# A new order of work in a batched two-branch cross-attention: image probabilities first, scores two pairs ahead, shift rows before the last loads

## Chip, cores and metric

The kernel runs on one core of a Trainium2 chip, in one launch. The metric is the device time of that launch in microseconds; lower is better. TensorE does matrix products and transposes, VectorE, ScalarE and GpSimd do elementwise work, and SyncE issues every DMA. Each engine takes its instructions in the order written; semaphores tie the engines together.

## What is computed

Eight batches of 256 queries with 320 channels attend, in 20 heads of 16 dimensions, to 112 text keys and, in a second softmax, to 8 image keys under a mask made of boxes. Cut to what matters:

```python
q = split_heads(x @ w_q)                                  # 8 x 20 x 256 x 16
out_text = sdpa(q, split_heads(text @ w_k), split_heads(text @ w_v))
out_ip = merge_heads(sdpa(q, split_heads(ip @ w_k_ip), split_heads(ip @ w_v_ip), mask=mask_ip))
out = (merge_heads(out_text) + out_ip) @ w_out + b_out + x
```

## The kernel before

**Precision.** Products of float32 are made of three products of a high and a low half: ScalarE writes the high half out of PSUM (the helpers `high_...`), VectorE the rest (`low_...`), and `three` (L387) multiplies. So each such tile is handed from TensorE to ScalarE to VectorE and back.

**Stages.** A prologue makes all keys and values. Then one step for each batch b (`every_step`, L235); in it, with c = b + 1:

- `score_a(c, k, n)` (L451) computes scores of the next batch with queries as rows, for query half n % 2 and head group n // 2 (4 heads), n = 0 to 9, into two PSUM banks. VectorE's `read_a` (L937) takes the row maxima and, in a second instruction, the image scores out of each bank; `score_a` of n waits for the read of n - 2.
- `transpose_max(c)` (L464) turns the maxima, `high_shift` and `low_shift` split them, and SyncE's `shifts` (L287) puts them by DMA below the queries, so that the next step's scores come out shifted.
- `score_b(b, k, p)` (L478), p = 0 to 9, computes shifted scores of a pair of heads with keys as rows; its first call waits for the shift rows. ScalarE's `probabilities` (L764) takes the exponential. `text_out` (L503) multiplies by values and a column of ones in three parts, `copy_text` (L779) takes the result out, `queries_first` (L526) turns it, and VectorE's `all_heads` (L1007) divides by the sums.
- The image branch: `image_max` (VectorE), `image_shift` (GpSimd, tile `ipd`), `image_exp` (ScalarE, tile `ipe`), `image_sum` (VectorE), `image_norm` (GpSimd, tile `ipp`), all for c in step b. In the next step `transpose_ip` (L489) turns `ipp` into the two banks `spare`, and `high_ip` (L771) and `low_ip` (L970) split it into the one tile `pip`.
- `outputs(b-1)` (L555) adds the text result of the batch before and its image part (from `pip`) in PSUM; `high_out` and `low_out` split this, `project_out(b-1, t)` (L567) multiplies by w_out, `add_residual` (L999) adds x and bias, `store` writes.
- `project_q(b+3)` (L423) projects the queries of three batches on, into `spare`; it needs `split_x(b+3)` of ScalarE (L719) and of GpSimd (L1103). `high_q` and `low_q` split them; SyncE writes them to DRAM and reads them back in another layout.

**What orders the work.** The order of each engine is written by hand in a function `step` (TensorE L581, ScalarE L799, VectorE L1011, GpSimd L1142, SyncE L306) and, for the last batch, `last_step`. `both(p, n)` (L587) is one `score_a` of the next batch and one `score_b` of this one. SyncE's loads of keys and queries for batch b + 2 come in two parts, pairs of heads below and from EARLY (L224): part 0 after b_ready says that EARLY pairs of batch b have been scored, part 1 after all ten. `score_a` waits for part 0 at n = 0 and for part 1 at n = EARLY (L453).

Waits that the steps of the prediction touch:

```python
high_ip(b):      act.wait_ge(o_ready, 2 * b)          # L774
transpose_ip(b): pe.wait_ge(ipp_done, b + 1)          # L490
                 pe.wait_ge(ql_done, 2 * (b + 3))     # L492
```

`o_ready` is raised twice by each `outputs`, `ql_done` once by each of the two parts of `low_q`.

Of the kernel before, what the change touches and what calls it, by code (L numbers as in the profile page):

```python
# [33 lines left out]
PAIRS = H // 2  # L34
QT = S // P
# [4 lines left out]
GROUPS = H // GROUP  # L40
# [45 lines left out]
def build(nc, xT, x, ctxT, ctx_ipT, bbox, wq, wk, wv, wk_ip, wv_ip, w_out, b_out, consts, out):  # L86
    ctx = ExitStack()
    with ctx:
# [132 lines left out]
        wvip_h, wvip_l = (w[:, :, 0:D] for w in (wkip_h, wkip_l))  # L221


        EARLY = 6  # L224
        pair_parts = (slice(0, EARLY), slice(EARLY, PAIRS))

        def exists(b):
# [16 lines left out]
        def _(sp):  # L244
# [61 lines left out]
            def step(b, k):  # L306
                if exists(b - 1) and exists(b + 3):
                    load_x(b + 3)
                residual(b)
                if exists(b + 2):  # L310
                    store_queries(b + 2, k)
                    sp.wait_ge(b_ready, PAIRS * b + EARLY)
                    for blk in range(3):
                        keys(b + 2, k, blk, 0)
                    queries(b + 2, k, 0)
                    sp.wait_ge(b_ready, PAIRS * (b + 1))
                    keys(b + 2, k, 0, 1)
                    keys(b + 2, k, 1, 1)
                if exists(b + 1):
                    shifts(b + 1, 1 - k)  # L320
                if exists(b + 2):
                    queries(b + 2, k, 1)
                    keys(b + 2, k, 2, 1)
                if exists(b - 1):
                    store(b - 1)

# [59 lines left out]
        def _(pe):  # L386
# [194 lines left out]
            def step(b, k):  # L581
                c = b + 1
                if not exists(c):
                    last_step(b, k)
                    return

                def both(p, n):  # L587
                    b_free(b, p)
                    score_a(c, 1 - k, n)
                    score_b(b, k, p)  # L590

                score_a(c, 1 - k, 0)
                score_a(c, 1 - k, 1)
                score_b(b, k, 0)
                score_b(b, k, 1)
                if exists(b - 1):
                    outputs(b - 1)
                score_a(c, 1 - k, 2)
                transpose_ip(b)
                both(2, 3)  # L600
                if exists(b - 1):
                    pe.wait_ge(pil_done, 2 * (b + 1))
                    project_out(b - 1, 0)
                both(3, 4)
                both(4, 5)
                if exists(b - 1) and exists(b + 3):
                    project_out(b - 1, 1)
                both(5, 6)
                text_out(b, 0)
                both(6, 7)  # L610
                both(7, 8)
                both(8, 9)
                if exists(b + 3):
                    text_out(b, 1)
                score_b(b, k, 9)
                transpose_max(c)
                if exists(b + 3):
                    if exists(b - 1):
                        pe.wait_ge(y_done, QT * b)
                    else:  # L620
                        pe.wait_ge(pil_done, 2)
                    project_q(b + 3)
                else:
                    text_out(b, 1)
                    project_out(b - 1, 1)
                text_out(b, 2)
                queries_first(b)

            def last_step(b, k):
                w = GROUP * TW  # L630
                for p in range(4):
                    score_b(b, k, p)
                outputs(b - 1)
                pe.wait_ge(y_done, QT * (b - 1))
                transpose_ip(b)
                score_b(b, k, 4)
                score_b(b, k, 5)
                pe.wait_ge(pil_done, 2 * (b + 1))
                project_out(b - 1, 0)
                score_b(b, k, 6)  # L640
                score_b(b, k, 7)
                text_out(b, 0)
                project_out(b - 1, 1)
                score_b(b, k, 8)
                score_b(b, k, 9)
                text_out(b, 1)

                rows_at = (a_bank[0], a_bank[1], b_bank[1])
                outs_at = (t_bank[0], t_bank[1], a_bank[0])

                def chunk_rows(n):
                    pe.wait_ge(t_copied, 3 * b + n + 1)
                    for t in range(QT):
                        for g in range(2 * n, min(2 * n + 2, GROUPS)):
                            at = 2 * w * t + w * (g % 2)
                            mm = rows_first(rows_at[n], at, t, g)
                    mm.then_inc(tq_ready, 1)

                def chunk_outputs(n):
                    pe.wait_ge(onq_done, b + n + 1)  # L660
                    for t in range(QT):
                        heads_first(outs_at[n][:, t * P:(t + 1) * P], t, n, start=t == 0)
                    image_out(outs_at[n][:, 0:S], n).then_inc(o_ready, 1)

                chunk_rows(0)
                text_out(b, 2, at=b_bank[0])
                chunk_rows(1)
                image_ready(b)
                chunk_outputs(0)
                chunk_rows(2)  # L670
                chunk_outputs(1)
                pe.wait_ge(y_done, QT * b)
                project_out(b, 0, [0], each=True)
                project_out(b, 1, [0], each=True)
                chunk_outputs(2)
                for j in (1, 2):
                    for t in range(QT):
                        project_out(b, t, [j], each=True)
# [20 lines left out]
            transpose_max(0)  # L699
            pe.wait_ge(ql_done, 4)  # L700
            project_q(2)
            pe.wait_ge(va_done, B)
            pe.wait_ge(low, len(splits))
            pe.wait_ge(ones_set, 4)
# [4 lines left out]
        def _(act):  # L709
# [89 lines left out]
            def step(b, k):  # L799
                c = b + 1  # L800
                if not exists(c):
                    last_step(b, k)
                    return
                probabilities(b, 0)
                probabilities(b, 1)
                if exists(b - 1):
                    high_out(b - 1)
                high_ip(b)
                probabilities(b, 2)
                probabilities(b, 3)  # L810
                if exists(b + 3):
                    act.wait_ge(q_ready, 2 * (b + 3))
                    split_x(b + 3)
                for p in range(4, 7):
                    probabilities(b, p)
                copy_text(b, 0)
                for p in range(7, PAIRS):
                    probabilities(b, p)
                high_shift(c)
                copy_text(b, 1)  # L820
                image_exp(c)
                if exists(b + 3):
                    high_q(b + 3, 0)
                copy_text(b, 2)
                if exists(b + 3):
                    high_q(b + 3, 1)

            def last_step(b, k):
                for p in range(3):
                    probabilities(b, p)  # L830
                high_out(b - 1)
                probabilities(b, 3)
                high_ip(b)
                for p in range(4, 8):
                    probabilities(b, p)
                copy_text(b, 0)
# [44 lines left out]
        def _(dve):  # L881
# [129 lines left out]
            def step(b, k):  # L1011
                c = b + 1
                if not exists(c):
                    last_step(b, k)
                    return
                read_a(c, 0)
                if exists(b + 2):
                    low_q(b + 2, 1)
                read_a(c, 1)
                if exists(b - 1):  # L1020
                    low_out(b - 1)
                read_a(c, 2)
                low_ip(b)
                read_a(c, 3)
                read_a(c, 4)
                if exists(b - 1):
                    add_residual(b - 1, 0)
                read_a(c, 5)
                if exists(b - 1) and exists(b + 3):
                    add_residual(b - 1, 1)  # L1030
                for n in range(6, 2 * GROUPS):
                    read_a(c, n)
                image_max(c)
                low_shift(c)
                image_sum(c)
                if exists(b + 3):
                    low_q(b + 3, 0)
                elif exists(b - 1):
                    add_residual(b - 1, 1)
                all_heads(b)  # L1040

            def last_step(b, k):
                low_out(b - 1)
                low_ip(b)
                add_residual(b - 1, 0)
                add_residual(b - 1, 1)

# [40 lines left out]
            low_shift(0)  # L1088
            image_sum(0)
            low_q(2, 0)  # L1090
            every_step(dve, step)


# [116 lines left out]
```

## Time and profile before

| | us |
|---|---|
| median of 2 timed runs | 237.73 (237.29 to 238.16) |
| profiled execution, its own time | 234.78 |
| its span | 233.0 |
| PE busy | 187.3 (80%) |
| DVE busy | 137.8 (59%) |
| ACT busy | 109.0 (47%) |
| POOL busy | 65.8 (28%) |
| mean granted TensorE clock | 0.934 of full |

The profile calls TensorE PE (its weight loads PEld), VectorE DVE, ScalarE ACT, GpSimd POOL and SyncE's queue SPq. Busy times are shares of one profiled execution; ends of matmuls are modelled and records overlap, so what work costs on TensorE is read from the start of one record to the start of the next. Many helpers share a line (L389 all three-way products, L882 all subtractions of VectorE), so a row is told apart by its tile.

### The profile page before, as it was taken

The page shows a single profiled execution, that of the slowest core. Times are in us where ns is not written, and L with a number is a line of the kernel's source. Part 1 is how long each engine was busy: PE and PEld are TensorE (multiplying, and loading weights), DVE is VectorE, ACT ScalarE, POOL GpSimd, SP SyncE. Part 2 cuts the span into 40 slices and gives each one's busy share as a digit, 9 for nine tenths or more (in the row PEclk, how much of TensorE's full clock was granted, in tenths as well). Part 3 has the DMA queues.
Part 4 walks back from the last instruction along what each step waited for, and adds up shares of the span by engine and source line. Part 5 has one row for each costly group of instructions (what it writes and reads, how often), then busy time and mean ns, then how long its engine had stood idle before and what let it go on. Part 6 is the DMA issues. An engine that isn't in the chain of part 4 may idle for free.

```text
span 233.0 us, 4034 instructions
## 1 busy us (share of the span) xinstructions
PE 187.3 (80%) x1416; PEld 158.6 (68%) x1416; DVE 137.8 (59%) x318; ACT 109.0 (47%) x218; POOL 65.8 (28%) x65
## 2 busy tenths in 40 slices
PE   0799999894848827899789869968996896999794
PEld 0699999793845616777677766868676656777563
DVE  0679797355268034684875768385658758454442
ACT  4563582223256221375546338552654645364640
POOL 9013052001307050065028106500932054015120
PEclk9999799999799955799999999997999999589999
DMA  6989245979588665526937492484377175003011
GB/s 228 392 284 315 93 133 141 234 182 266 114 272 202 185 159 163 190 49 147 275 105 158 122 295 50 129 248 151 100 159 245 44 172 157 1 2 118 3 56 56
DMA packets 35267, 37.26 MB, mean 160 GB/s; under 512 B 11184, under 2 KB 32432, under 8 KB 35120
## 3 DMA queue, kind: packets, MB, share of 16 engines
q1 hardware_dynamic: 35248, 37.01, 54.9%
q8 instruction: 11, 0.18, 0.4%
q14 instruction: 8, 0.07, 0.1%
HBM read 25.22 MB, written 11.45 MB: 157 GB/s over the span
## 4 chain that ended last, share of the span: by engine, by line
PE 43%; SPq 19%; DMA 16%; DVE 11%; ACT 6%; issue 4%; DVEq 0%; ACTq 0%
PE spare L389 13%; SPq L268 11%; DMA q_dram<-q_l 7%; PE t_banks L515 5%; PE b_bank L484 5%; SPq L284 4%; PE t_banks L389 4%; PE a_bank L458 3%; PE a_bank L389 3%; DVE pip L882 3%; DVE ctx_hl L882 3%; PE b_bank L389 3%; PE t_banks L542 3%; DMA key_w<-shift 2%; DMA qs<-shift 2%
## 5 line engine op out<-in xcount | busy, mean ns | idle before, releaser
L768 ACT ACTIVATE raw<-b_bank 112x512 f32<-112x512 f32 x76 | 43.3, 600 | 57.2 <-PE b_bank L484 56.9
L945 DVE TENSOR_REDUCE negmax<-a_bank 128x4 f32<-128x448 f32 x80 | 49.7, 622 | 22.3 <-PE a_bank L458 21.2
L1096 POOL TENSOR_TENSOR x_l<-x_raw,x_h 128x768 fp32r<-128x768 f32 x8 | 16.0, 1995 | 92.5 <-ACT x_h L722 92.5
L389 PE MATMUL spare<-wo_h,ctx_hl 128*128 128x320 f32 x80 | 21.4, 336 | 12.8 <-DVE pip L882 12.7
L389 PEld LDWEIGHTS spare<-wo_h,ctx_hl 128*128 128x128 f32 x80 | 14.4, 196 | 16.0 <-DVE pip L882 14.3
L515 PE MATMUL t_banks<-raw,vt 112*32 112x256 f32 x312 | 22.5, 399 | 1.3 <-ACT raw L768 1.3
L484 PE MATMUL b_bank<-qs,ks 100*112 100x256 f32 x80 | 17.2, 307 | 3.4 <-DMA qs<-shift 3.2
L458 PE MATMUL a_bank<-key_w 96*128 96x240 f32 x80 | 18.1, 318 | 2.1 <-DVE ips L948 1.5
L389 PE MATMUL spare<-x_l,wq_h 128*128 128x256 f32 x72 | 19.6, 287 | 0.0
L458 PE MATMUL a_bank<-ks,qs 96*128 96x240 f32 x80 | 16.6, 307 | 3.2 <-DMA qs<-q_dram 2.3
L458 PEld LDWEIGHTS a_bank<-key_w 96*128 96x128 f32 x80 | 13.5, 212 | 5.5 <-ACT raw L768 4.6
L389 PE MATMUL spare<-x_h,wq_h 128*128 128x256 f32 x48 | 14.4, 301 | 2.9 <-POOL x_l L1096 2.9
L458 PEld LDWEIGHTS a_bank<-ks,qs 96*128 96x128 f32 x80 | 12.7, 203 | 5.9 <-ACT raw L768 3.0
L484 PE MATMUL b_bank<-key_w 100*112 100x256 f32 x72 | 14.8, 302 | 1.9 <-DMA key_w<-shift 1.7
L484 PEld LDWEIGHTS b_bank<-qs,ks 100*112 100x112 f32 x80 | 12.5, 195 | 5.5 <-DMA qs<-shift 3.8
L1139 POOL TENSOR_TENSOR xb<-late,bias 128x640 f32<-128x640 f32 x8 | 12.4, 1552 | 12.8 <-DMA late<-x 6.9
L389 PE MATMUL spare<-wo_l,ctx_hl 128*128 128x320 f32 x48 | 15.4, 322 | 0.0
L788 ACT COPY late<-t_banks 128x512 f32<-128x512 f32 (+1 forms) x23 | 11.9, 517 | 7.0 <-PE t_banks L515 7.0
L523 PE MATMUL t_banks<-con,late 128*128 128x128 f32 x70 | 10.8, 296 | 4.8 <-ACT late L788 4.8
L948 DVE TENSOR_TENSOR ips<-a_bank,mask 128x32 f32<-128x32 f32 x80 | 14.4, 181 | 0.0
L389 PEld LDWEIGHTS spare<-x_l,wq_h 128*128 128x128 f32 x72 | 14.3, 199 | 0.0
L882 DVE TENSOR_TENSOR ctx_hl<-t_banks,ctx_hl 128x512 fp32r<-128x512 f32 (+2 forms) x16 | 8.6, 539 | 9.6 <-ACT ctx_hl L795 9.1
(131 smaller groups left out, 413.6 us busy)
## 6 DMA issues: line engine op xcount, KB each, us to landing
x_raw<-xT SPq DMA_DIRECT2D x8, 384.0 KB, 4.1
q_dram<-q_h SPq DMA_DIRECT2D x8, 384.0 KB, 4.6
q_dram<-q_l SPq DMA_DIRECT2D x8, 384.0 KB, 5.1
late<-x SPq DMA_DIRECT2D x8, 320.0 KB, 4.1
qs<-q_dram SPq DMA_DIRECT2D x12, 192.0 KB, 3.4
key_w<-q_dram SPq DMA_DIRECT2D x12, 192.0 KB, 3.4
out<-late SPq DMA_DIRECT2D x7, 320.0 KB, 2.6
raw<-ctxT SPq DMA_DIRECT2D x4, 448.0 KB, 6.2
```

The source lines that it names most:

```text
L268: sp.dma_start(ks[k][r:r + DH, pairs, ab, :].bitcast(F32), k_dram[blk % 2, pairs, ab, :, c, :].rearrange("p d n -> d p n")).then_inc(ks_in ...
L389: mm = pe.matmul(out_ap, lhsT, rhs, start=start and n == 0, stop=stop and n == len(products) - 1, **more)
L458: mm = pe.matmul(a_bank[n % 2][:, 2 * KEYS * p:2 * KEYS * (p + 1)], qs[k][0:STACK, 2 * g + p, t * P:(t + 1) * P], ks[k][0:STACK, 2 * g + p ...
L484: mm = pe.matmul(banks[p % len(banks)][0:TEXT, S * ab:S * ab + S], ks[k][0:STACK + SHIFT, p, ab, 0:TEXT], qs[k][0:STACK + SHIFT, p, :], st ...
L515: mm = pe.matmul(bk[32 * j:32 * j + 32, S * (g % 2):S * (g % 2) + S], vt[:, b, h * VW:h * VW + 32], probs[:, h // 2, S * (h % 2):S * (h % ...
L768: nc.scalar.activation(probs[:, p, :], b_banks(b)[p % len(b_banks(b))][0:TEXT, :], ACT.Exp, scale=SCALE).then_inc(p_done, 1)
L788: copy(tsb[:, 2 * part:2 * part + n, :], src[:, 0:S * n].rearrange("p (g n) -> p g n", g=n)).then_inc(t_copied, 1)
L882: sub = lambda o, a, b: nc.vector.tensor_tensor(o, a, b, ALU.subtract)
L945: nc.vector.tensor_reduce(negmax[:, t, :, 2 * g:2 * g + 2].rearrange("p a q -> p q a"), s[:, :, 0:TEXT].rearrange("p (q a) n -> p q a n", ...
L948: nc.vector.tensor_tensor(ips[:, t, heads, :], s[:, :, TEXT:KEYS], mask[:, t, c, :].unsqueeze(1).to_broadcast([P, GROUP, IP]), ALU.add).th ...
L1096: sub = lambda o, a, b: nc.gpsimd.tensor_tensor(o, a, b, ALU.subtract)
L1139: nc.gpsimd.tensor_tensor(xb[:], x_res[:], bias[:].unsqueeze(1).to_broadcast([P, QT, D]), ALU.add).then_inc(xb_done, 1)
```

## The change

- SyncE: EARLY is 4 in place of 6; the shift rows are issued right after the loads of part 0, then come the queries and all six key loads of part 1.
- TensorE: a step begins with `transpose_ip(b)`; `both` runs from (0, 2) to (7, 9), that is, score_a two ahead of score_b; score_a 0 and 1 of the batch after the next one stand behind the query projection at the step's end (and once in the prologue).
- ScalarE: `high_ip(b)` stands first; `split_x(b+3)` stands behind `copy_text(b, 0)`, after probability 4, in place of behind probability 3.
- VectorE: `low_ip(b)` stands first; read_a 0 and 1 of the batch after the next one and the second part of `low_q(b+3)` stand between its first part and `all_heads(b)`.

```diff
--- before.py
+++ after.py
@@ -221,7 +221,7 @@
         wvip_h, wvip_l = (w[:, :, 0:D] for w in (wkip_h, wkip_l))
 
 
-        EARLY = 6
+        EARLY = 4
         pair_parts = (slice(0, EARLY), slice(EARLY, PAIRS))
 
         def exists(b):
@@ -313,14 +313,13 @@
                     for blk in range(3):
                         keys(b + 2, k, blk, 0)
                     queries(b + 2, k, 0)
-                    sp.wait_ge(b_ready, PAIRS * (b + 1))
-                    keys(b + 2, k, 0, 1)
-                    keys(b + 2, k, 1, 1)
                 if exists(b + 1):
                     shifts(b + 1, 1 - k)
                 if exists(b + 2):
+                    sp.wait_ge(b_ready, PAIRS * (b + 1))
                     queries(b + 2, k, 1)
-                    keys(b + 2, k, 2, 1)
+                    for blk in range(3):
+                        keys(b + 2, k, blk, 1)
                 if exists(b - 1):
                     store(b - 1)
 
@@ -589,29 +588,26 @@
                     score_a(c, 1 - k, n)
                     score_b(b, k, p)
 
-                score_a(c, 1 - k, 0)
-                score_a(c, 1 - k, 1)
-                score_b(b, k, 0)
-                score_b(b, k, 1)
+                transpose_ip(b)
+                both(0, 2)
+                both(1, 3)
                 if exists(b - 1):
                     outputs(b - 1)
-                score_a(c, 1 - k, 2)
-                transpose_ip(b)
-                both(2, 3)
+                both(2, 4)
+                both(3, 5)
                 if exists(b - 1):
                     pe.wait_ge(pil_done, 2 * (b + 1))
                     project_out(b - 1, 0)
-                both(3, 4)
-                both(4, 5)
+                both(4, 6)
+                text_out(b, 0)
+                both(5, 7)
                 if exists(b - 1) and exists(b + 3):
                     project_out(b - 1, 1)
-                both(5, 6)
-                text_out(b, 0)
-                both(6, 7)
-                both(7, 8)
-                both(8, 9)
+                both(6, 8)
+                both(7, 9)
                 if exists(b + 3):
                     text_out(b, 1)
+                score_b(b, k, 8)
                 score_b(b, k, 9)
                 transpose_max(c)
                 if exists(b + 3):
@@ -623,16 +619,18 @@
                 else:
                     text_out(b, 1)
                     project_out(b - 1, 1)
+                if exists(c + 1):
+                    score_a(c + 1, k, 0)
+                    score_a(c + 1, k, 1)
                 text_out(b, 2)
                 queries_first(b)
 
             def last_step(b, k):
                 w = GROUP * TW
+                transpose_ip(b)
                 for p in range(4):
                     score_b(b, k, p)
                 outputs(b - 1)
-                pe.wait_ge(y_done, QT * (b - 1))
-                transpose_ip(b)
                 score_b(b, k, 4)
                 score_b(b, k, 5)
                 pe.wait_ge(pil_done, 2 * (b + 1))
@@ -699,6 +697,8 @@
             transpose_max(0)
             pe.wait_ge(ql_done, 4)
             project_q(2)
+            score_a(1, 1, 0)
+            score_a(1, 1, 1)
             pe.wait_ge(va_done, B)
             pe.wait_ge(low, len(splits))
             pe.wait_ge(ones_set, 4)
@@ -801,20 +801,17 @@
                 if not exists(c):
                     last_step(b, k)
                     return
+                high_ip(b)
                 probabilities(b, 0)
                 probabilities(b, 1)
                 if exists(b - 1):
                     high_out(b - 1)
-                high_ip(b)
-                probabilities(b, 2)
-                probabilities(b, 3)
-                if exists(b + 3):
-                    act.wait_ge(q_ready, 2 * (b + 3))
-                    split_x(b + 3)
-                for p in range(4, 7):
+                for p in range(2, 5):
                     probabilities(b, p)
                 copy_text(b, 0)
-                for p in range(7, PAIRS):
+                if exists(b + 3):
+                    split_x(b + 3)
+                for p in range(5, PAIRS):
                     probabilities(b, p)
                 high_shift(c)
                 copy_text(b, 1)
@@ -826,11 +823,11 @@
                     high_q(b + 3, 1)
 
             def last_step(b, k):
+                high_ip(b)
                 for p in range(3):
                     probabilities(b, p)
                 high_out(b - 1)
                 probabilities(b, 3)
-                high_ip(b)
                 for p in range(4, 8):
                     probabilities(b, p)
                 copy_text(b, 0)
@@ -1013,23 +1010,21 @@
                 if not exists(c):
                     last_step(b, k)
                     return
-                read_a(c, 0)
-                if exists(b + 2):
-                    low_q(b + 2, 1)
-                read_a(c, 1)
+                low_ip(b)
+                read_a(c, 2)
+                read_a(c, 3)
                 if exists(b - 1):
                     low_out(b - 1)
-                read_a(c, 2)
-                low_ip(b)
-                read_a(c, 3)
                 read_a(c, 4)
+                read_a(c, 5)
+                read_a(c, 6)
                 if exists(b - 1):
                     add_residual(b - 1, 0)
-                read_a(c, 5)
+                read_a(c, 7)
                 if exists(b - 1) and exists(b + 3):
                     add_residual(b - 1, 1)
-                for n in range(6, 2 * GROUPS):
-                    read_a(c, n)
+                read_a(c, 8)
+                read_a(c, 9)
                 image_max(c)
                 low_shift(c)
                 image_sum(c)
@@ -1037,11 +1032,16 @@
                     low_q(b + 3, 0)
                 elif exists(b - 1):
                     add_residual(b - 1, 1)
+                if exists(c + 1):
+                    read_a(c + 1, 0)
+                    read_a(c + 1, 1)
+                if exists(b + 3):
+                    low_q(b + 3, 1)
                 all_heads(b)
 
             def last_step(b, k):
+                low_ip(b)
                 low_out(b - 1)
-                low_ip(b)
                 add_residual(b - 1, 0)
                 add_residual(b - 1, 1)
 
@@ -1088,6 +1088,9 @@
             low_shift(0)
             image_sum(0)
             low_q(2, 0)
+            low_q(2, 1)
+            read_a(1, 0)
+            read_a(1, 1)
             every_step(dve, step)
```

## Rows read from the trace of the kernel before

**Rows 1.** The chain that ended last, in order of time: start us, us, what
```profile
97.25 1.44 PE spare L389 x8
...
157.97 2.50 PE spare L389 x8
...
179.55 1.44 PE spare L389 x8
...
217.65 1.44 PE spare L389 x8
```

**Rows 2.** Waits of PE from 130.9 to 151.1: us in total, times, longest
```profile
PE spare L389 <- DVE pip L882: 2.1, 1, 2.1
...
PE b_bank L484 <- DMA key_w<-shift: 0.7, 1, 0.7
```

**Rows 3.** Timeline of step 3, front: start us, us, engine line op out<-in
```profile
132.82 1.08 ACT L768 ACTIVATE raw<-b_bank 112x512 f32<-112x512 f32 x2 [2.31 <-PE b_bank L484]
...
132.86 0.82 PE L542 MATMUL t_banks<-con,late 128*128 128x128 f32 x6
...
134.11 0.28 PE L389 MATMUL t_banks<-pip,vip_l 128*64 128x256 f32 x1
...
134.45 0.82 PE L498 MATMUL spare<-con,ipp 128*64 128x128 f32 x6
...
134.81 1.14 DVE L882 TENSOR_TENSOR ctx_hl<-t_banks,ctx_hl 128x512 fp32r<-128x512 f32 x2 [0.76 <-ACT ctx_hl L795]
...
135.09 0.58 ACT L775 CAST pip<-spare 64x512 fp32r<-64x512 f32 x1
...
136.74 1.02 DVE L882 TENSOR_TENSOR pip<-spare,pip 64x512 fp32r<-64x512 f32 x2
...
137.78 0.63 DVE L945 TENSOR_REDUCE negmax<-a_bank 128x4 f32<-128x448 f32 x1
...
138.32 0.18 DVE L948 TENSOR_TENSOR ips<-a_bank,mask 128x32 f32<-128x32 f32 x1
...
139.07 0.39 PE L458 MATMUL a_bank<-ks,qs 96*128 96x240 f32 x2
...
139.54 0.39 PE L458 MATMUL a_bank<-ks,qs 96*128 96x240 f32 x2
```

**Rows 4.** Timeline of step 3, ScalarE, GpSimd and VectorE in its second half
```profile
140.23 0.61 ACT L721 CAST x_h<-x_raw 128x512 fp32r<-128x512 f32 x1
...
140.85 0.40 ACT L722 CAST x_h<-x_raw 64x256 fp32r<-64x256 f32 x1
...
141.33 1.83 POOL L1096 TENSOR_TENSOR x_l<-x_raw,x_h 128x768 fp32r<-128x768 f32 x1 [11.41 <-ACT x_h L722]
...
147.18 0.75 POOL L1123 TENSOR_TENSOR ipd<-ips,ipm 128x320 f32<-128x320 f32 x1
...
148.00 0.47 ACT L762 ACTIVATE ipe<-ipd 128x320 f32<-128x320 f32 x1
...
149.35 0.66 DVE L882 TENSOR_TENSOR q_l<-spare,q_h 128x512 fp32r<-128x512 f32 x1
...
153.35 0.41 DVE L882 TENSOR_TENSOR q_l<-spare,q_h 128x256 fp32r<-128x256 f32 x1
```

**Rows 5.** Timeline of step 3, its end, with SyncE's issues
```profile
141.73 1.07 PE L515 MATMUL t_banks<-raw,vt 112*32 112x256 f32 x16
...
146.84 2.32 SPq L268 DMA_DIRECT2D key_w<-k_dram  x4
...
149.20 1.28 SPq L290 DMA_DIRECT2D qs<-shift  x2
...
150.06 1.44 PE L523 MATMUL t_banks<-con,late 128*128 128x128 f32 x10
```

**Rows 6.** Timeline at the start of step 1, TensorE
```profile
88.05 1.21 PE L458 MATMUL a_bank<-ks,qs 96*128 96x240 f32 x4 [1.20 <-DMA qs<-q_dram]
```

**Rows 7.** Windows in step 4: us, busy time by engine, granted clock, DMA
```profile
158.00:160.00 2.00, 2.00 (x7) 2.00 (x8) 0.67 (x2) 0.00 (x0) 0.00 (x0) 0.50 0.81 285
```

## Prediction

> **What bounds the kernel now.** I read the chain that ended last first. The output projection (`project_out`, L389) of each batch lies on it [rows 1], so its start is a clock mark of the loop: from 97.25 to 157.97 there are three periods, 20.24 us each; the fourth is 21.58; the two after it, in which no queries are projected, take 38.10 together. Then I asked the waits of TensorE over one period, from 130.9 to 151.1 [rows 2]: 2.1 us until VectorE has the low half of the image probabilities (`low_ip`) and 0.7 until the shift rows have landed. Then the timeline of that step for durations and for the distance of one record to the next [rows 3 to 5]. The reader is to see that no engine is full: TensorE has 15.9 us of work in a period (transposes 0.58, ten pairs of scores 4.6, `outputs` 1.4, two output projections 2.5, two and a half `text_out` 2.6, `queries_first` 1.2, `transpose_max` 0.14, query projection 2.9, each the distance from its first record to the next kind's) and stands in short waits for 4.3; what counts is the order in which four engines hand work to each other. So I lay the new order out from 0, where TensorE begins `transpose_ip(b)`, in a step 1 to 4, with the distances of these rows.
>
> **Front of the step.** Six transposes take 0.58 (134.45 to the next record), a pair of scores 0.46 (139.07 to 139.54) [rows 3]. So both(0,2), both(1,3) end at 0.58 + 0.92 = 1.5, and `outputs(b-1)` takes 134.11 + 0.28 - 132.86 = 1.53, to 3.05. `high_ip(b)`, now ahead of everything on ScalarE, waits for `o_ready` of 2b, which is the end of `outputs(b-1)`, because that reads the one buffer `pip`. It can't use the early transposes: it starts at 3.1, its first half lands at 3.65. Queued behind it on ScalarE are probabilities 0 and 1 (two in 1.08) and `high_out(b-1)`: they start at 3.8, and the first half of `on_h` (0.58 like that of `pip`) is there at 5.4. On VectorE `low_ip` waits with it, and read_a 2 and 3 stand behind it: 3.7 + 1.04 + 0.72 = 5.45 for the first (its second record ends 0.72 after the first began), 6.1 for the second (0.64 from one to the next, as a read overlaps the end of the one before), then the first half of `low_out` (0.69 of the 1.14) to 6.75. TensorE waits for a bank at score_a 4 from 3.05 to 5.5, and starts `project_out` at 6.8. Before, from the step's first scores (130.9, where the window of [rows 2] begins) to `project_out` it was 137.81 - 130.9 = 6.9, with a pair of scores less done. So the 2.1 us wait isn't removed: 2.5 us stand at score_a 4 in its place, 0.8 us of score work is done in it that came later, and 0.46 (score_a 0, 1) went to the end of the step before.
>
> The Trainium skill, TensorE: Matmul & The Clock Gate, section "Architectural detail: the array is 16× 32×32, not 1× 128×128", says that ScalarE and VectorE keep strictly to the order of their queue. This speaks against putting a late wait first; if the work behind could pass it, `high_out` and read_a would be done first and `project_out` would start about 1.4 us sooner, which over four periods takes 5.6 off the sum. The trace agrees so far as it shows each of these engines only in the order written.
>
> **Middle and the hidden chain.** `project_out` 6.8 to 8.05 (137.81 to 139.07), both(4,6) to 8.5, `text_out` 0 to 9.55 (1.07 [rows 5]). ScalarE then copies it (0.58 for 512 columns as at 135.09, the next instruction some 0.1 before the end) and only now splits x: 10.05 to 11.1 (1.02) [rows 4]. In the kernel before the split followed probability 3. GpSimd starts `x_l` at 11.15, and from there to the end of `ipd` it is one unbroken run: 141.33 to 147.93, 6.6 us [rows 4]. So `ipd` is done at 17.75, exp at 18.3, and the low half of the queries begins 149.35 - 148.00 = 1.35 after exp began, at 19.2. New behind it on VectorE are read_a(c+1, 0) and (1), 0.57 + 2 x 0.64, then `low_q` part 1 (0.41): done at 21.45. The next `transpose_ip` waits for just that (`ql_done`), as it writes the same bank.
>
> TensorE is earlier. both(5,7), `project_out` 1 and both(6,8) end at 11.6. Probability 5 starts behind the split at 11.1 and ends at 11.7 (0.6; 0.54 for each that follows), so both(7,9) ends at 12.2 and `text_out` 1 waits for probability 7 until 13.05; with it and two score_b, `transpose_max` is at 14.5. 0.14 and 2.9 of query projection, 0.46 of the two new score_a, 0.57 of `text_out` 2 and 1.4 for `queries_first` [rows 5] end at 19.95. It then stands 1.5 us. The shift rows leave SyncE at about 16 in place of behind four key loads, so the 0.7 us wait goes [rows 2, 5]: covered by 1.5 us of another wait. **The period becomes 21.5**, by 15.9 of work and 5.6 of waits.
>
> SyncE: 2 shift DMAs, then 3 query and 6 key loads, 0.45 each, are out by 21.2 and landed by 23.7 (a last load at some 2.5); score_a 4 wants them at 21.5 + 5.5 = 27. Nothing for it, with 3.3 us to spare. If these were the bound, it would be up to 1 us a step.
>
> **Steps 5 and 6** have no query projection and no split. The same laying out gives `transpose_max` at 12.4, `text_out` 1 and `project_out` 1 (1.0 + 1.2), 0.46, 0.57, 1.2: 16.9, and 16.45 without the two new score_a. Bounds: 16 (all work, no waits but the 2.5) to 18.
>
> **Step 0 and the way into step 1.** score_a of batch 2 waits for its queries until 88.05 [rows 6] in both orders; it now comes with `text_out` 2 and `queries_first` behind it, where these were done before. With TensorE at 1.2 GHz there (two score_a in 1.21, nearly twice the usual) these cost some 2.9, transposes 1.2; the loads are smaller (4 pairs for 6, about 0.7 sooner) and the shifts 1.9 sooner. The mark at 97.25 goes to 98.7: +1.4, between -1 and +3. **The last step** has the marks in the same places (`project_out` at 6.65, then 15.35 to the end as in 217.65 to 233.0): 0, between -1 and +1.5.
>
> **The clock.** In [rows 7] the granted clock is 0.50 (1.2 GHz) right after the wait of step 4, where TensorE had stood still since the scores before it; the fourth period is 1.4 longer than its like for it. It fell once more in step 6, which is 1.7 longer than step 5 (38.10 = 18.2 + 19.9). My layout is at full clock; I put two such falls in again, at 1.7 each: a slow `project_out` (2.50 for 1.43 [rows 1]) and part of `text_out` lie on the path. The wait is no shorter than before, so no fewer.
>
> **Sum.** Step 0/1 +1.4; four periods 4 x 21.5 - 82.3 = +3.7; steps 5, 6: 33.35 - 38.10 = -4.75; clock 2 x 1.7 = +3.4; last 0. Together +3.75 on a span of 233.0, whose execution took 234.78. The median of the two timed runs is 237.73, 2.95 above it; I add to the median: **241.5 us**, 1.6% more.
>
> **Rivals.**
> - *The clock falls in most steps.* TensorE now does only 0.9 us of work between 3.05 and 6.8, where before it stood for 2.1 and worked on both sides. If it falls in five places and not two: 3 x 1.7 = +5.1, 246.6 us. From the third fall on the result is slower by over 2%. For it: longer idle time, and a second wait of 1.5 at the step's end. Against: of the five such waits in steps 2 to 6 three left the clock alone.
> - *The GpSimd chain doesn't set the end of the step.* If `ipd` comes 1.5 us sooner than I have it, the period is TensorE's own, 19.95: 4 x 1.55 = 6.2 less, 235.3 us; if the clock then also stays up it is 231.9. For it: steps 5 and 6 show what the order is worth without the chain. Against: 6.6 us without a gap [rows 4], and the split is behind `text_out` 0 in the written order.
> - *Late loads.* Part one is now 6 pairs and wanted at score_a 4 instead of 6. 1 us in five steps on top: 246; it needs landings of 6 us and more, which a busy queue could give.
> - *The change does nothing*: the waits only trade places, 237.7. I count it with the second.
>
> **Chances.** Forecast (238.5 to 244) 0.40; clock 0.25; no GpSimd bound 0.25; late loads 0.10. Faster by over 2% (below 233.0) is half the second rival, 0.12; slower (above 242.5) the clock, half the loads and a third of the forecast, 0.44; within 2% 0.44. Two per cent is about what a measurement of this kernel tells from no change. Range 233.5 to 247.5: the forecast, most of the second rival and of the first.
>
> **What would show it.** Right: in a step of the changed kernel TensorE waits about 2.5 us at L458 (score_a 4) for VectorE or ScalarE, hardly for the shift rows, and about 1.5 us at L498 for `q_l`; `ipd` starts over 3 us after `transpose_max`; `x_l` follows `text_out` 0; marks 21.5 apart in steps 1 to 4 and about 17 apart after. Wrong: marks at 20 or less, no wait at L498, `ipe` early, or DMA waits at score_a 4.

## The result and the profile after

The changed kernel takes 247.29 us (median of 11 runs, 243.83 to 250.10), the kernel before 236.45 (10 runs, 233.08 to 238.31). The ratio is 1.048, 95% interval 1.041 to 1.056: slower by 4.8%, where 1.6% was forecast. The profiled execution has a span of 245.2 us against 233.0, so 12.2 us are to be accounted for. Each ratio in this document compares the runs that the TensorE clock disturbed least, so it can differ from the quotient of the medians, and it is missing where too few such runs were taken.

The same seven marks as in [rows 1], the first record of each `project_out(b-1, 0)`, from the timeline of TensorE of the changed kernel (start us, us, engine, line, operation). L388 there is L389 of before.

```profile
99.72 0.60 PE L388 MATMUL spare<-wo_h,ctx_hl 128*128 128x320 f32 x1
...
123.03 0.39 PE L388 MATMUL spare<-wo_h,ctx_hl 128*128 128x320 f32 x1
...
146.41 0.38 PE L388 MATMUL spare<-wo_h,ctx_hl 128*128 128x320 f32 x1
...
168.43 0.47 PE L388 MATMUL spare<-wo_h,ctx_hl 128*128 128x320 f32 x1
...
191.53 0.39 PE L388 MATMUL spare<-wo_h,ctx_hl 128*128 128x320 f32 x1
...
211.00 0.39 PE L388 MATMUL spare<-wo_h,ctx_hl 128*128 128x320 f32 x1
...
228.42 0.38 PE L388 MATMUL spare<-wo_h,ctx_hl 128*128 128x320 f32 x1 [1.28 <-DVE ctx_hl L879]
```

The first mark is 2.5 us later than before. The four periods that follow take 91.8 us against 82.3: 23.3, 23.4, 22.0, 23.1. The two after them take 36.9 against 38.1, and from the last mark to the end it is 16.8 against 15.35. So 2.5 + 9.5 - 1.2 + 1.4 = 12.2.

The waits of TensorE in one step, 139.4 to 161.3, the counterpart of [rows 2] (waiting engine, tile, line, what it waited for: us, times, longest):

```profile
PE a_bank L457 <- DVE ips L945: 2.6, 1, 2.6
PE spare L497 <- DVE q_l L879: 1.2, 1, 1.2
PE t_banks L514 <- ACT raw L768: 0.7, 1, 0.7
```

The wait for `pip` and that for the shift rows are gone, and a longer one at score_a 4 and one at `transpose_ip` have come. How the first arises is in the timeline of this step, the counterpart of [rows 3]:

```profile
139.45 0.82 PE L497 MATMUL spare<-con,ipp 128*64 128x128 f32 x6 [1.16 <-DVE q_l L879]
...
142.28 0.28 PE L388 MATMUL t_banks<-pip,vip_l 128*64 128x256 f32 x1
142.66 0.58 ACT L775 CAST pip<-spare 64x512 fp32r<-64x512 f32 x1 [5.02 <-PE t_banks L388]
...
143.27 1.01 DVE L879 TENSOR_TENSOR pip<-spare,pip 64x512 fp32r<-64x512 f32 x2 [2.79 <-ACT pip L775]
143.40 1.08 ACT L768 ACTIVATE raw<-b_bank 112x512 f32<-112x512 f32 x2
144.31 0.63 DVE L942 TENSOR_REDUCE negmax<-a_bank 128x4 f32<-128x448 f32 x1
...
145.18 0.46 PE L457 MATMUL a_bank<-ks,qs 96*128 96x240 f32 x2 [2.62 <-DVE ips L945]
```

The transposes are issued at 139.45, but ScalarE's copy of them starts at 142.66, behind the last product of `outputs`: an idle ScalarE for 5.0 us with two probabilities behind it, an idle VectorE for 2.8 with read_a 2 (144.31) behind it, and a TensorE that gets its bank back at 145.18.

The second half of the same step, the counterpart of [rows 4]:

```profile
149.38 0.59 ACT L788 COPY late<-t_banks 128x512 f32<-128x512 f32 x1 [0.43 <-PE t_banks L514]
...
149.86 0.62 ACT L721 CAST x_h<-x_raw 128x512 fp32r<-128x512 f32 x1
...
150.98 1.82 POOL L1099 TENSOR_TENSOR x_l<-x_raw,x_h 128x768 fp32r<-128x768 f32 x1 [12.98 <-ACT x_h L722]
...
156.84 0.74 POOL L1126 TENSOR_TENSOR ipd<-ips,ipm 128x320 f32<-128x320 f32 x1
...
157.61 0.47 ACT L762 ACTIVATE ipe<-ipd 128x320 f32<-128x320 f32 x1 [1.29 <-POOL ipd L1126]
...
158.96 0.63 DVE L879 TENSOR_TENSOR q_l<-spare,q_h 128x512 fp32r<-128x512 f32 x1
...
160.76 0.41 DVE L879 TENSOR_TENSOR q_l<-spare,q_h 128x256 fp32r<-128x256 f32 x1
161.32 0.82 PE L497 MATMUL spare<-con,ipp 128*64 128x128 f32 x6 [1.17 <-DVE q_l L879]
```

From `x_l` to the end of `ipd` it is 6.6 us again (150.98 to 157.58); from there the chain runs through exp, the sums, `low_q`, two reads and `low_q` to the next `transpose_ip`. The step from 139.45 to 161.32 takes 21.9 us.

Windows of step 4 of the changed kernel, as in [rows 7] (us, busy time of PE, PEld, DVE, ACT, POOL, granted clock, DMA share, GB/s):

```profile
166.00:168.00 2.00, 0.94 (x7) 0.86 (x7) 1.97 (x6) 1.30 (x4) 0.00 (x0) 0.99 1.01 357
168.00:170.00 2.00, 2.00 (x10) 2.00 (x9) 1.91 (x6) 0.99 (x2) 0.00 (x0) 0.50 0.15 40
170.00:172.00 2.00, 2.00 (x19) 1.63 (x22) 0.78 (x3) 0.41 (x1) 0.00 (x0) 0.66 0.32 65
```

The granted clock is down to 0.50, 1.2 GHz, right behind the long wait; such a stretch is called a fall of the clock below. It happens in steps 1, 2, 4 and 5 and once in the last step; steps 3 and 6 are spared, and the period from step 3 on is the one of 22.0.

### The profile page after: what moved, and what is told of

It is laid out like the page before. It is cut to its first block, busy times and chain, and to the rows that moved or that the text cites. A ratio compares the mean times of both kernels' runs of the same rounds, so it can differ in the third digit from the quotient of the medians.

```text
span 245.2 us, 4039 instructions
## 1 busy us (share of the span) xinstructions
PE 193.0 (79%) x1416; PEld 162.2 (66%) x1416; DVE 136.4 (56%) x318; ACT 109.4 (45%) x218; POOL 65.8 (27%) x65
## 4 chain that ended last, share of the span: by engine, by line
PE 31%; issue 31%; POOL 13%; DVE 7%; SPq 7%; ACT 6%; DMA 3%; DVEq 0%; POOLq 0%; ACTq 0%
PE spare L388 9%; SPq L268 5%; POOL x_l L1099 4%; PE t_banks L514 4%; PE t_banks L388 3%; PE a_bank L388 3%; PE a_bank L457 3%; POOL xb L1142 3%; PE b_bank L388 2%; PE b_bank L483 2%; ACT raw L768 2%; DMA x_raw<-xT 2%; DMA raw<-ctxT 2%; POOL vip_h L1118 2%; POOL ipd L1126 1%
## 5 line engine op out<-in xcount | busy, mean ns | idle before, releaser
L514 PE MATMUL t_banks<-raw,vt 112*32 112x256 f32 x312 | 24.7, 432 | 3.4 <-ACT raw L768 3.4
L388 PE MATMUL spare<-wo_h,ctx_hl 128*128 128x320 f32 x80 | 23.0, 357 | 1.4 <-DVE ctx_hl L879 1.3
L388 PE MATMUL spare<-x_l,wq_h 128*128 128x256 f32 x72 | 21.1, 305 | 0.0
L775 ACT CAST pip<-spare 64x512 fp32r<-64x512 f32 x8 | 4.6, 578 | 34.2 <-PE t_banks L388 33.0
L388 PE MATMUL spare<-x_h,wq_h 128*128 128x256 f32 x48 | 15.4, 320 | 4.8 <-POOL x_l L1099 4.8
L388 PEld LDWEIGHTS spare<-wo_h,ctx_hl 128*128 128x128 f32 x80 | 15.7, 214 | 4.1 <-issue 3.6
L879 DVE TENSOR_TENSOR pip<-spare,pip 64x512 fp32r<-64x512 f32 (+1 forms) x16 | 8.1, 546 | 18.5 <-ACT pip L775 18.4
L388 PE MATMUL spare<-wo_l,ctx_hl 128*128 128x320 f32 x48 | 16.6, 347 | 0.0
L514 PEld LDWEIGHTS t_banks<-raw,vt 112*32 112x32 f32 x312 | 8.5, 120 | 11.6 <-ACT raw L768 5.0
L1142 POOL TENSOR_TENSOR xb<-late,bias 128x640 f32<-128x640 f32 x8 | 12.5, 1558 | 13.0 <-DVE late L1002 8.4
L388 PEld LDWEIGHTS spare<-x_l,wq_h 128*128 128x128 f32 x72 | 15.6, 216 | 0.0
L388 PE MATMUL spare<-x_h,wq_l 128*128 128x256 f32 x48 | 14.7, 305 | 0.0
```

Of the source, the lines that this page charges most:

```text
L388: mm = pe.matmul(out_ap, lhsT, rhs, start=start and n == 0, stop=stop and n == len(products) - 1, **more)
L514: mm = pe.matmul(bk[32 * j:32 * j + 32, S * (g % 2):S * (g % 2) + S], vt[:, b, h * VW:h * VW + 32], probs[:, h // 2, S * (h % 2):S * (h % ...
L879: sub = lambda o, a, b: nc.vector.tensor_tensor(o, a, b, ALU.subtract)
L1142: nc.gpsimd.tensor_tensor(xb[:], x_res[:], bias[:].unsqueeze(1).to_broadcast([P, QT, D]), ALU.add).then_inc(xb_done, 1)
```

## The experiments

**The one tile `pip`.** The first question was whether the head-of-queue wait explains the time. A second tile takes what makes `high_ip` wait away.

```diff
-        pip = sb("pip", [P, XC, S], F32R)
+        pips = [sb(f"pip{n}", [P, XC, S], F32R) for n in range(2)]
...
             def high_ip(b):
-                if b:
-                    act.wait_ge(o_ready, 2 * b)
+                if b > 1:
+                    act.wait_ge(o_ready, 2 * (b - 1))
+                pip = pips[b % 2]
```

(`low_ip` and `image_out` take `pips[b % 2]` as well.)

> The changed kernel with two tiles pip, one for even and one for odd batches, so that high_ip(b) waits for the outputs of two batches before and not for outputs(b-1). Theory (the one tile holds up ScalarE and VectorE at the head of their queues): high_ip starts within 1 us of transpose_ip, the 2.6 us wait of TensorE at score_a 4 falls below 0.7, project_out starts 1.5 to 2.3 us sooner in each step, the split of x with it, and the run is 8 to 16 us shorter than the changed kernel (ratio to before 0.97 to 1.01). Rival (the order of the queues is harmless, the clock alone costs the time): under 3 us shorter, ratio 1.035 or more.

Measured: 222.28 us (4 runs), ratio to before 0.957 (0.942 to 0.971). That is 25.0 us less than the changed kernel and more than the theory gave. Its timeline in the same place, and four of its marks:

```profile
133.62 0.82 PE L497 MATMUL spare<-con,ipp 128*64 128x128 f32 x6 [1.29 <-DVE q_l L880]
...
134.25 0.58 ACT L776 CAST pip<-spare 64x512 fp32r<-64x512 f32 x1 [2.58 <-PE spare L497]
...
134.86 1.02 DVE L880 TENSOR_TENSOR pip<-spare,pip 64x512 fp32r<-64x512 f32 x2 [0.22 <-ACT pip L776]
...
136.45 0.28 PE L388 MATMUL t_banks<-pip,vip_l 128*64 128x256 f32 x1
...
136.78 0.46 PE L457 MATMUL a_bank<-ks,qs 96*128 96x240 f32 x2
...
118.69 0.38 PE L388 MATMUL spare<-wo_h,ctx_hl 128*128 128x320 f32 x1
...
138.00 0.39 PE L388 MATMUL spare<-wo_h,ctx_hl 128*128 128x320 f32 x1
...
157.31 0.39 PE L388 MATMUL spare<-wo_h,ctx_hl 128*128 128x320 f32 x1
...
176.62 0.38 PE L388 MATMUL spare<-wo_h,ctx_hl 128*128 128x320 f32 x1
```

`high_ip` starts 0.6 us after the transposes begin, and score_a 4 follows `outputs` with no wait. The period is 19.3 us each time, 2.6 to 2.7 us under the undisturbed one of the changed kernel, and there is no fall of the clock from step 2 on until the last half microsecond of the run. `project_out` starts 4.4 us into the step and not 7.0.

**Is the second tile worth anything by itself?** The same edit in the kernel before.

> The kernel before with two tiles pip and nothing else. There high_ip stands behind high_out, which waits for the same outputs, so the second tile frees nothing. Theory (the gain of e1 is the changed order, which needs the second tile): ratio 0.995 to 1.005. Rival (the second tile is worth something by itself): ratio 0.98 or less.

Measured: 236.41 us (10 runs), ratio 1.002 (0.996 to 1.009). The gain needs the changed order; the changed order needs the tile.

**Who is late, the image work or what stands behind it?** One tile as in the change, but the image work goes two places back.

```diff
-                high_ip(b)
                 probabilities(b, 0)
                 probabilities(b, 1)
+                high_ip(b)
...
-                low_ip(b)
                 read_a(c, 2)
                 read_a(c, 3)
+                low_ip(b)
```

> The changed kernel with its one tile pip, but high_ip behind probabilities 0 and 1 on ScalarE and low_ip behind read_a 2 and 3 on VectorE. Theory (not the image work is late, it is what stands behind it in two queues that is late): the wait at score_a 4 goes, project_out starts 1.2 to 1.6 us sooner in each step, no falls of the clock for want of a 2.6 us wait, 10 to 14 us less than the changed kernel, ratio to before 0.985 to 1.01. Rival (the late start of the image split itself holds project_out, whatever stands behind it): ratio 1.03 or more.

Measured: 234.37 us (10 runs), ratio 1.003 (0.996 to 1.009), 12.9 us less than the changed kernel with the work and the tile unchanged.

```profile
133.38 0.82 PE L497 MATMUL spare<-con,ipp 128*64 128x128 f32 x6 [1.19 <-DVE q_l L879]
...
134.69 1.08 ACT L768 ACTIVATE raw<-b_bank 112x512 f32<-112x512 f32 x2 [3.16 <-PE b_bank L483]
...
136.32 0.39 PE L457 MATMUL a_bank<-ks,qs 96*128 96x240 f32 x2
...
136.58 0.58 ACT L775 CAST pip<-spare 64x512 fp32r<-64x512 f32 x1 [0.80 <-PE t_banks L388]
...
139.07 0.38 PE L388 MATMUL spare<-wo_h,ctx_hl 128*128 128x320 f32 x1 [1.67 <-DVE ctx_hl L879]
```

`high_ip` still starts 3.2 us into the step, as in the changed kernel, but score_a 4 no longer waits and `project_out` starts at 5.7 and not at 7.0. The period is 20.6 us where the clock holds. So the wait costs by what is queued behind it; the run moves both queues at once and does not tell which of the two matters more. One point of the expectation failed: the clock still fell, in step 3 of the profiled execution and once more near its end; TensorE waits 1.7 us in one piece here. The Trainium skill, TensorE: Matmul & The Clock Gate, section "Architectural detail: the array is 16× 32×32, not 1× 128×128", says that ScalarE and VectorE keep strictly to the order of their queue. These two runs agree: in the changed kernel probability 0 starts at 143.40, behind `high_ip` at 142.66 and 3.95 us into the step, here at 134.69, 1.3 us into it.

**The clock.** Products of no use fill the long wait; nothing else changes.

```diff
+                if exists(b + 2):
+                    for n in range(6):
+                        pe.matmul(spare[1][96:P, D:D + 192], vt[:, b, 0:32], con[0:TEXT, 0:192], start=True, stop=True,
+                                  skip_group_check=True)
```

> The changed kernel with six matrix products of no use behind each outputs(b-1) (32 rows of an unused part of a bank, 192 columns, some 0.3 us each), in the 2.6 us in which TensorE stands still. Theory (falls of the clock cost 1.2 to 1.7 us each, and there are five): no half-clock stretch in steps 2 to 6, marks 22.0 us apart in steps 2 to 4, 5 to 8 us shorter, ratio to before 1.015 to 1.03. Rival (the longer chain alone costs the time): no gain, ratio 1.045 to 1.055.

Measured: 240.95 us (4 runs), ratio 1.038 (1.023 to 1.052), 6.3 us less than the changed kernel although there is more work. The gain is of the size expected, but the ratio lies between what the theory and what the rival named, and its interval overlaps that of the changed kernel (1.041 to 1.056). So the marks carry this reading, not the times:

```profile
124.54 0.38 PE L388 MATMUL spare<-wo_h,ctx_hl 128*128 128x320 f32 x1
...
146.40 0.38 PE L388 MATMUL spare<-wo_h,ctx_hl 128*128 128x320 f32 x1
...
168.25 0.39 PE L388 MATMUL spare<-wo_h,ctx_hl 128*128 128x320 f32 x1
...
190.12 0.38 PE L388 MATMUL spare<-wo_h,ctx_hl 128*128 128x320 f32 x1
```

They are 21.9 us apart, each time, and the windows around them show the clock at full. The two periods after them take 35.4 us. So 21.9 and 35.4 are the lengths of the chain, and what the changed kernel has over them is the clock: 1.4, 1.5, 0.2, 1.2 and 1.5 us, 5.85 together. In the last step, which has no such products, the clock still falls (226.6 to 229.7). The same in the kernel before, with five products ahead of its 2.1 us wait:

> The kernel before with five matrix products of no use (192 columns, some 0.3 us each) ahead of its 2.1 us wait for the low half of the image probabilities. Theory (two falls of the clock, 1.4 and 1.7 us, and they come with that wait): no fall in steps 2 to 6, ratio 0.98 to 0.995, and less spread of the times. Rival (the clock costs nothing on the path): ratio 1.0 to 1.005.

Measured: 232.43 us (10 runs, 230.53 to 235.00) beside 235.77 of the kernel before (20 runs, 231.10 to 240.85): the median is 1.4% lower and the spread smaller (standard deviation 1.4 against 2.4 us). The ratio is 0.998 (0.991 to 1.004), between what the theory and what the rival named; by it nothing is shown. In its profiled execution the granted clock stays at full from step 2 on.

**The chain behind the split.** `split_x` goes from behind `copy_text(b, 0)` to right behind `high_out(b-1)`.

> The changed kernel with split_x(b+3) ahead of probability 2 on ScalarE, right behind high_out(b-1), in place of behind copy_text(b, 0). Theory (the GpSimd chain behind the late split sets the end of the step): x_l starts some 4 us sooner in a step, the wait at transpose_ip for q_l goes and that of text_out 1 for probability 7 too, steps 1 to 4 get 1.2 to 2 us shorter each, together 5 to 8 us (ratio to before 1.015 to 1.03). Rival (clock alone): within 1.5 us of the changed kernel. Second rival (the front of the step is what counts, and probability 2 is now 1 us late): no gain, or up to 2 us longer.

Measured: 241.96 us (4 runs, 233.99 to 243.51; no ratio), 5.3 us less than the changed kernel. The period without a fall is 20.4 us (marks at 142.46, 162.89), and the wait at `transpose_ip` is 0.4 us in the whole run where it was 5.3. `x_l` starts 7.2 us into the step (142.73 against 135.51) in place of 11.5. The theory holds; the chain was worth 1.4 us a step, 21.9 less 20.4. One point of it failed: `text_out` 1 still waits 0.7 us a step for a probability. In two steps ScalarE already waits for x to land, by 1.1 and 0.3 us.

**The two reads in front of `low_q`.**

```diff
-                if exists(c + 1):
-                    read_a(c + 1, 0)
-                    read_a(c + 1, 1)
                 if exists(b + 3):
                     low_q(b + 3, 1)
+                if exists(c + 1):
+                    read_a(c + 1, 0)
+                    read_a(c + 1, 1)
                 all_heads(b)
```

> The changed kernel with the second part of low_q ahead of read_a(c+1, 0) and (1) on VectorE. If the two reads in front of low_q cost what transpose_ip waits (1.2 us), steps 1 to 4 get 1.2 us shorter, 5 us in all. My own count: all_heads still ends at the same moment and outputs(b-1) wait for it, so only 0.2 to 0.4 us a step can be had, 1 to 2 us in all, ratio to before 1.04.

Measured: 246.30 us (5 runs), ratio 1.049 (1.029 to 1.069). The shortest period is 21.5 (marks at 145.38, 166.88) in place of the 21.9 of the chain, so 0.4 us, the upper end of my own count, and too little for the median to show. The wait at `transpose_ip` goes from 5.3 to 0.5 us in the run, and one for `all_heads` (1.9 us in all) takes part of its place.

**SyncE's part alone**, in the kernel before:

> The kernel before with the SyncE part of the change alone: EARLY 4, the shift rows ahead of all part 1 loads, queries ahead of keys. Theory (this part is harmless and takes away the 0.7 us wait for the shift rows): steps 1 to 5 get 0.3 to 0.7 us shorter, 2 to 3 us in all, ratio 0.985 to 1.0; score_a 4 does not wait for a DMA. Rival (late loads): a DMA wait at score_a 4 in each step, ratio over 1.01.

Measured: 233.50 us (4 runs), ratio 0.984 (0.968 to 1.000): at the edge of what can be told. From step 1 on TensorE has no DMA wait at all; where the clock holds, the shift rows are issued 13.1 us into the step (168.07 against 155.00) and not 14.75 (149.20 against 134.45 in the kernel before). But the steps get only 0.1 to 0.2 us shorter (marks at 96.48, 116.60, 136.74) and not 0.3 to 0.7: a wait of 0.5 us for `all_heads` stands in the place of the one for the DMA. In the changed kernel TensorE waits for a DMA only in step 0 (4.3 us, for the queries of batch 2), so this part is not where the time went. With two tiles pip, where steps are shorter, a load of part 1 is late once, by 1.1 us.

**Looking for a better version.** All three edits together (two tiles, the split right behind `high_out`, `low_q` first):

> The changed kernel with two tiles pip, the split of x right behind high_out, and the second part of low_q ahead of the two reads. With two tiles alone the period is 19.3 us, of which 1.3 are the wait at transpose_ip for q_l. Theory (what is left is the GpSimd chain behind the split): x_l starts 3 to 4 us sooner, the wait at transpose_ip falls below 0.3, the period goes to 17.8 to 18.4, 4 to 6 us in all, ratio to before 0.93 to 0.945. Rival (another chain is hardly shorter): ratio 0.95 to 0.96, as with two tiles alone.

Measured: 228.54 us (4 runs, 223.48 to 231.12; no ratio). My theory failed: it is slower than two tiles alone; even its fastest run is above their median.

```profile
140.47 0.62 ACT L721 CAST x_h<-x_raw 128x512 fp32r<-128x512 f32 x1 [2.08 <-DMA x_raw<-xT]
...
142.18 0.68 PE L457 MATMUL a_bank<-ks,qs 96*128 96x240 f32 x2 [1.56 <-ACT raw L768]
```

With the step this short, x has not landed when ScalarE comes to the split: SyncE issues its load at 136.23, behind the loads of part 1. ScalarE waits 2.1 us with probabilities 2 to 4 behind it, TensorE waits for a bank, and the clock falls. The period from 163.00 to 183.12 has no fall, but ScalarE waits 1.5 us for x in it, and it is 20.1 us long and not 19.3; so the late load costs time by itself too. It is the fault of the change over again, a late wait ahead of work that was ready. To tell the two remaining edits apart:

> Two tiles pip and the second part of low_q ahead of the two reads. In the run with one tile this gave 0.5 us a step. Theory: here too, the period is 18.8 to 19.0 and not 19.3, ratio to before 0.94 to 0.955. Rival (the early split and not this order made the run with all three slow): this one is no slower than two tiles alone; if it is slower (over 0.965), the order of low_q is to blame.

Measured: 221.95 us (4 runs), ratio 0.951 (0.939 to 0.962), period 19.1 (marks at 115.60, 134.67, 153.80), 0.2 us shorter than with two tiles alone and 0.1 over what I expected. `low_q` isn't to blame. Then the split at a place where ScalarE has nothing else and x has landed, between probability 4 and the copy of `text_out` 0:

> As the one before, with the split of x between probability 4 and copy_text(b, 0). ScalarE stands idle there, and the x tile has landed by then (it came too late for a split behind high_out). Theory (what is left of the period is the chain split, GpSimd, exp, low_q, transpose_ip): x_l starts 0.5 to 0.9 us sooner and the period is as much shorter, 18.0 to 18.5, ratio 0.93 to 0.945. Rival (TensorE's own chain is the bound by now): as the one before.

Measured: 221.54 us (4 runs), ratio 0.945 (0.929 to 0.960), period 18.9 (116.06, 134.90, 153.84).

```profile
136.84 0.60 ACT L768 ACTIVATE raw<-b_bank 112x512 f32<-112x512 f32 x1 [1.21 <-PE b_bank L483]
137.33 0.61 ACT L721 CAST x_h<-x_raw 128x512 fp32r<-128x512 f32 x1
...
138.38 0.59 ACT L789 COPY late<-t_banks 128x512 f32<-128x512 f32 x1
138.43 1.85 POOL L1101 TENSOR_TENSOR x_l<-x_raw,x_h 128x768 fp32r<-128x768 f32 x1 [9.93 <-ACT x_h L722]
```

`x_l` starts 3.5 us after the mark at 134.90; with two tiles alone it was 4.6 (142.57 against 138.00). The period is 0.2 us shorter and not 0.5 to 0.9, so the rival is nearer: the split chain is no longer what ends last. These three versions lie within each other's intervals, and all beat both kernels.

## Why the prediction was wrong

The mechanism of the step held. The term that failed most is the clock, priced as two falls where there were five; the lengths of steps 5 and 6, of the hidden chain and of the start were too short as well.

- **Front of the step: right.** `high_ip` waits for `outputs`, 3.2 us into the step (forecast 3.1); score_a 4 waits 2.6 us (2.5); `project_out` starts at 7.0 (6.8). e1, e8 and e12 show the cause.
- **The hidden chain: right, 0.4 us short.** `x_l` at 11.5 (11.15), 6.6 us to the end of `ipd` (6.6), `transpose_ip` waits 1.2 (1.5), step 21.9 (21.5). The handoffs of the front and the middle are each 0.1 to 0.2 longer than I had them. Over four periods (87.45 in e4 against 86.0) that is 1.45 us. One of my signs was set wrong: `ipd` starts 2.3 us after `transpose_max` (156.84 against 154.56), and my own layout had 2.5, not over 3.
- **"It can't use the early transposes"** was read right, and I didn't draw what lies in it: that one more tile turns the order from a loss into a gain of 4%. Which part of the new order gives that gain stays open.
- **Step 0 and 1:** +2.5 against +1.4, inside its bounds. What makes up the 1.1 between them stays open.
- **Steps 5 and 6: mis-sized.** 33.35 forecast, 35.4 measured with the clock held up. The text part after `project_out` waits for probabilities one by one (214.60 and 216.02 lie on the chain that ended last), which I had let pass too quickly: `text_out` 1 starts 13.3 us into step 6 (217.30 against 203.98), and I had it at about 12.5. Its second `project_out` and `queries_first` take 1.37 us each, where I had 1.2.
- **Clock: the term that failed most.** I put in two falls at 1.7 us, "no shorter than before, so no fewer". There were four in the steps and one in the last step. The four come to 5.85 us (above), the fifth to 1.4. That is 7.3 us for 3.4: each fall was cheaper than I had it, but there were five. I gave this rival 246.6 us and a chance of 0.25. It is the case that came, but that its time is so near the measured 247.29 is in part luck: it had 8.5 us for the clock, and the terms too short elsewhere make up the rest. The layout had a longer wait (2.5 for 2.1) and a second one of 1.5; I named both in favour of this rival and still forecast no more falls than before.
- **The end of the run.** From the last mark to the next `project_out` it is 4.31 us, with two tiles 2.81, for the same records and with no wait of TensorE in between. These are the first records of both in the changed kernel, a window between them, and the same two records with two tiles:

```profile
228.42 0.38 PE L388 MATMUL spare<-wo_h,ctx_hl 128*128 128x320 f32 x1 [1.28 <-DVE ctx_hl L879]
...
230.00:231.00 1.00, 1.00 (x9) 0.75 (x11) 0.49 (x1) 0.46 (x1) 0.00 (x0) 0.50 0.00 0
...
232.73 0.43 PE L388 MATMUL spare<-wo_h,ctx_hl 128*128 128x320 f32 x1
...
207.72 0.38 PE L388 MATMUL spare<-wo_h,ctx_hl 128*128 128x320 f32 x1 [0.78 <-DVE ctx_hl L880]
...
210.53 0.42 PE L388 MATMUL spare<-wo_h,ctx_hl 128*128 128x320 f32 x1
```

  So the 1.4 us at the end are the clock. The probabilities that start 1.5 us late there, behind `high_ip`, lie ahead of the mark, in the term of steps 5 and 6.
- **Late loads, no GpSimd bound, and the change doing nothing** are out: e5 and the waits, e2, and the result.

The misses are 1.1 (start), 1.45 (periods), 2.05 (steps 5 and 6) and 3.9 (clock), 8.5 together; with the forecast of +3.75 they make the 12.2 of the spans.

## What to carry to other kernels

Before an operation is put at the head of an engine's queue, look up every wait it makes, the one that frees its output tile too: the input may be early and the tile late, and then all that stands behind it is late. A second tile for a value that is read across the step boundary can decide what an order is worth: here the new order had the ratio 1.048 with one tile and 0.957 with two, and in the old order the second tile was worth nothing (1.002). When a wait of TensorE grows, count falls of its clock as part of its price, and after each improvement look again at which loads have landed, since a shorter step makes them late.

## What the runs showed of the hardware

With the wait of 2.6 us in one piece, or right behind it, the clock fell to half in four of six steps (in e2 and e3 too), with the 2.1 us wait of the kernel before in two of five (steps 2 to 6), and with 1.7 us in the reordered queues (e12) still in one step. In the last step, where TensorE waits 1.5 and then 1.2 to 1.3 us, the clock fell in all five profiled runs of the new order with one tile (the changed kernel, e2, e3, e4, e12) and in none of the four with two, where the one wait left is 0.8 us. Six products of 192 columns in the gap kept the clock at full in steps 2 to 6; the last step, which has none, fell even so. One fall cost 1.2 to 1.5 us of the path in the changed kernel, and 1.6 in e12 (a period of 22.25 beside 20.6). Nothing here shows how the chip decides on a fall: the same wait was followed by one in some steps and not in others.
